# A four-layer network on one core: front, layer 0, expert weights and layer 1's rotation rearranged

### Which function is being tuned?

```python
xn = _layernorm(x)
# layer 0, branch 1: 8 chunks of 64 positions, F = 512, in order
def step(carry, x_chunk):
    a0, a1, a2, acc_loss = carry
    h = silu(x_chunk @ a0) * (x_chunk @ a2)
    out = h @ a1
    chunk_loss = mean((out - x_chunk) ** 2)
    decay = 1.0 - 0.001 * chunk_loss
    return (a0 * decay, a1 * decay, a2 * decay, acc_loss + chunk_loss), out
# layer 0, branch 2: each token goes to its top 4 of 64 experts
sel_val, sel_idx = top_k(sigmoid(xn @ expert_sel.T), 4)
out = sum over the 4 of sel_val * (relu(xn @ keys[e]) @ values[e])
x = x + branch1 + branch2
# layer 1: q and k are normalised, then rotated in pairs
out_r = tr * cos - ti * sin
out_i = tr * sin + ti * cos
...
# layers 2 and 3: a convolution, a mixture of 8 experts, a scan, an attention over heads
```

### What does the change do?

- Front: the loop runs one step longer and takes `choose` three batches behind instead of two; the four one-hot comparisons of a batch are one instruction; the second half's positions are copied from PSUM by ACT, and its picks are taken by DVE at the end of the first two chunks of the chunked product, where `name_experts` no longer waits behind one of them.
- Chunked product: three PSUM buffers each for the two products up instead of two, issued up to three ahead of the product down; the decay of a chunk is computed with one operation less behind the loss.
- Experts of layer 0: keys and values lie interleaved in `arena`, so that one copy brings both for a slot, and one call loads the expert numbers of all of an engine's slots of a group.
- Layer 1: the product of swapped pairs goes from GpSimd to DVE.

```diff
-                sp.dma_start(keys, A["L0_ffn_keys"].rearrange("e i h -> i e h")).then_inc(sem("experts0_in"), 16)
-                sp.dma_start(values, A["L0_ffn_values"].rearrange("e h o -> h e o")).then_inc(sem("experts0_in"), 16)
+                sp.dma_start(keys_values[:, :, 0, :], A["L0_ffn_keys"].rearrange("e i h -> i e h")).then_inc(sem("experts0_in"), 16)
+                sp.dma_start(keys_values[:, :, 1, :], A["L0_ffn_values"].rearrange("e h o -> h e o")).then_inc(sem("experts0_in"), 16)
...
+                for q in range(2):
+                    act.wait_ge(s("positions"), 3 + q)
+                    act.activation(positions1[:, q], POS[q][:], ACT.Copy).then_inc(s("positions1"), 1)
...
+            def pick(dve, h, k):
+                for q in range(2):
+                    n = (h * K0 + k) * 2 + q
+                    mine = slice(h * TH + q * TBH, h * TH + (q + 1) * TBH)
+                    if k == 0:
+                        if h:
+                            dve.wait_ge(s("positions1"), q + 1)
+                        else:
+                            dve.wait_ge(s("positions"), q + 1)
+                    if n:
+                        dve.wait_ge(s("placef"), n)
+                    position = positions1[:, q] if h else POS[q][:]
+                    dve.tensor_tensor(picked, hot[:, k, mine, :], position.rearrange("p (t e) -> p t e", e=E0), ALU.mult).then_inc(s("picked"), 1)
+                    dve.wait_ge(s("picked"), n + 1)
+                    dve.tensor_reduce(placef0[:, k, mine], picked, AX.X, ALU.add).then_inc(s("placef"), 1)
+                    dve.wait_ge(s("placef"), n + 1)
+                    dve.tensor_copy(place0[k][:, mine], placef0[:, k, mine]).then_inc(sem(f"places0_{h}"), 1)
...
-                    for k in range(K0):
-                        dve.tensor_tensor(hot[:, k, tiles_of(b), :], iota_bf[:].unsqueeze(1).broadcast_to([P, TPB, E0]),
-                                          idx_bf[:, k, :].unsqueeze(2).broadcast_to([P, TPB, E0]), ALU.is_equal).then_inc(s("hot"), 1)
-                    dve.wait_ge(s("hot"), K0 * (b + 1))
+                    dve.tensor_tensor(hot[:, 0:K0, tiles_of(b), :], iota_bf[:].unsqueeze(1).unsqueeze(1).broadcast_to([P, K0, TPB, E0]),
+                                      idx_bf[:].unsqueeze(3).broadcast_to([P, K0, TPB, E0]), ALU.is_equal).then_inc(s("hot"), 1)
+                    dve.wait_ge(s("hot"), b + 1)
...
-                for i in range(B + 2):
+                for i in range(B + 3):
                     if 1 <= i <= B:
                         invert(i - 1)
-                    if i >= 2:
-                        choose(i - 2)
+                    if i >= 3:
+                        choose(i - 3)
                     if 1 <= i <= B:
                         scale(i - 1)
                     if i == BH + 2:
                         lay_out(0)
-                        pick(0, 0)
-                        pick(0, 1)
+                        pick(dve, 0, 0)
                     if i == BH + 3:
-                        pick(0, 2)
-                        pick(0, 3)
+                        pick(dve, 0, 1)
+                        pick(dve, 0, 2)
+                    if i == BH + 4:
+                        pick(dve, 0, 3)
                 lay_out(1)
-                pick(1, 0)
                 name_experts()
-                for k in range(1, K0):
-                    pick(1, k)
...
+        H0, H2, DOWN, LOSS = PS[0:3], PS[3:6], PS[6], PS[7]
+        STEPS = NCH * FC
+
         def fast_pe(pe):
-            def up(c, f):
-                n = c * FC + f
-                if n >= 2:
-                    pe.wait_ge(sem("silu"), n - 1)
-                pe.matmul(PS[n % 2][:], W0[:, f * P:(f + 1) * P], chunk(xn, c), start=True, stop=True).then_inc(sem("h0"), 1)
-                if n >= 2:
-                    pe.wait_ge(sem("gated"), n - 1)
-                pe.matmul(PS[2 + n % 2][:], W2[:, f * P:(f + 1) * P], chunk(xn, c), start=True, stop=True).then_inc(sem("h2"), 1)
-
-            def down(c, f):
-                n = c * FC + f
+            def up(n):
+                if n >= STEPS:
+                    return
+                c, f = divmod(n, FC)
+                if n >= 3:
+                    pe.wait_ge(sem("silu"), n - 2)
+                pe.matmul(H0[n % 3][:], W0[:, f * P:(f + 1) * P], chunk(xn, c), start=True, stop=True).then_inc(sem("h0"), 1)
+                if n >= 3:
+                    pe.wait_ge(sem("gated"), n - 2)
+                pe.matmul(H2[n % 3][:], W2[:, f * P:(f + 1) * P], chunk(xn, c), start=True, stop=True).then_inc(sem("h2"), 1)
+
+            def down(n):
+                c, f = divmod(n, FC)
                 pe.wait_ge(sem("gated"), n + 1)
                 if f == 0 and c >= 1:
                     pe.wait_ge(sem("fast_added"), c)
-                m = pe.matmul(PS[4][:], W1[:, f, :], gated[:, n % 2, :], start=(f == 0), stop=(f == FC - 1))
-                m.then_inc(sem("down"), 1)
-
-            for c in range(NCH):
-                if c == 0:
-                    up(c, 0)
-                for f in range(FC):
-                    if f < FC - 1:
-                        up(c, f + 1)
-                    elif c < NCH - 1:
-                        up(c + 1, 0)
-                    down(c, f)
+                pe.matmul(DOWN[:], W1[:, f, :], gated[:, n % 2, :], start=(f == 0), stop=(f == FC - 1)).then_inc(sem("down"), 1)
+
+            def loss(c):
                 pe.wait_ge(sem("loss_p"), c + 1)
                 if c >= 1:
-                    pe.wait_ge(sem("decay_step"), c)
-                pe.matmul(PS[5][:, 0:1], ones_loss[:], loss_p[:], start=True, stop=True).then_inc(sem("loss"), 1)
+                    pe.wait_ge(sem("scale_d"), 1 + 2 * c)
+                pe.matmul(LOSS[:, 0:1], ones_loss[:], loss_p[:], start=True, stop=True).then_inc(sem("loss"), 1)
+
+            up(0)
+            up(1)
+            for n in range(STEPS):
+                if n == 0 or n % FC:
+                    up(n + 2)
+                down(n)
+                if n % FC == FC - 1:
+                    up(n + 3)
+                    loss(n // FC)
...
                 dve.scalar_tensor_tensor(as_chunk(miss), o, scale_d[:, 1:2], chunk(xn, c), ALU.mult, ALU.subtract).then_inc(sem("miss"), 1)
                 dve.scalar_tensor_tensor(chunk(xT, c), o, scale_d[:, 1:2], chunk(xT, c), ALU.mult, ALU.add).then_inc(sem("fast_added"), 1)
+                dve.tensor_scalar(decay_step[:], scale_d[:, 0:1], -LR, None, ALU.mult).then_inc(sem("decay_step"), 1)
                 dve.wait_ge(sem("loss"), c + 1)
-                dve.tensor_scalar(decay_step[:], PS[5][:, 0:1], -LR, 1.0, ALU.mult, ALU.add).then_inc(sem("decay_step"), 1)
                 dve.wait_ge(sem("decay_step"), c + 1)
                 dve.wait_ge(sem("fast_added"), c + 1)
-                dve.tensor_tensor(scale_d[:, 0:1], scale_d[:, 0:1], decay_step[:], ALU.mult).then_inc(sem("scale_d"), 1)
+                dve.scalar_tensor_tensor(scale_d[:, 0:1], LOSS[:, 0:1], decay_step[:], scale_d[:, 0:1], ALU.mult, ALU.add).then_inc(sem("scale_d"), 1)
                 dve.wait_ge(sem("scale_d"), 2 + 2 * c)
                 dve.tensor_tensor(scale_d[:, 1:2], scale_d[:, 0:1], scale_d[:, 0:1], ALU.mult).then_inc(sem("scale_d"), 1)
+                if c < K0 // 2:
+                    pick_places(dve, 1, 2 * c)
+                    pick_places(dve, 1, 2 * c + 1)
...
+                pair_now = xn[:].rearrange("p (r s c) -> p r s c", r=4, s=BL)
+                up_now, down_now = (pair_now[:, :, :, i * D:(i + 1) * D] for i in range(2))
+            slots_of = {"dve": (0, 3), "act": (3, 4)}
+            engine_of = {"dve": mybir.EngineType.DVE, "act": mybir.EngineType.Activation}
...
+                if half is not None:
+                    a, b = slots_of[who]
+                    _, chosen = nc.values_load_multi_w_load_instructions(row[0:1, bass.ds(n * G + a, b - a)], engines=[engine_of[who]],
+                                                                         min_val=0, max_val=E0 - 1)
+                    for j, e in zip(range(a, b), chosen):
+                        last = copy(pair_now[:, r % 4, j, :], arena[:, bass.ds(e * (2 * D), 2 * D)])
+                    last.then_inc(s(f"weights_{who}"), 1)
+                    return
...
                     dve.tensor_tensor(part_c, normed, table_c, ALU.mult).then_inc(s("part_c"), 1)
+                    if b:
+                        dve.wait_ge(s("rotated"), b)
+                    swapped = normed.rearrange("p t (w two) -> p (t w) two", two=2)[:, :, ::-1]
+                    dve.tensor_tensor(part_s.rearrange("p t (w two) -> p (t w) two", two=2), swapped,
+                                      table_s.rearrange("p t (w two) -> p (t w) two", two=2), ALU.mult).then_inc(s("part_s"), 1)
...
             def pool_prog(pool):
-                def swapped_part(b):
-
-                    if b == 0:
-                        pool.wait_ge(s("prep"), 1 + 4 * TPB + 2)
```

(35 more changed lines are left out.)

### What does the profiler show before the change?

The page is one execution under the profiler, slowest core; times in us unless marked ns, Lnnn a source line. Parts: engine busy times, 40 slices in busy tenths (PEclk is TensorE's granted clock), DMA queues, the critical chain, the costliest instruction groups (busy, mean ns, idle before and its releaser), DMA issues.

```text
span 1301.4 us, 19652 instructions
## 1 busy us (share of the span) xinstructions
PE 988.0 (76%) x5464; PEld 714.6 (55%) x5466; DVE 794.6 (61%) x2174; ACT 429.2 (33%) x879; POOL 460.0 (35%) x491
## 2 busy tenths in 40 slices
PE   6646886877777566676669478899768799998886
PEld 4532332767667434354446145699644588886443
DVE  3685334555455566776763523577646688886888
ACT  4221222444445233334433223333212223322322
POOL 2077777000440146665410071111270365661000
PEclk9557998899899866767777778899867799998999
DMA  9978511555575311111006061011110000000000
GB/s 295 283 181 243 186 50 57 167 161 162 159 200 166 95 25 38 39 39 35 17 1 194 1 206 54 23 56 53 40 49 9 1 1 2 1 1 1 25 17 25
DMA packets 166656, 109.19 MB, mean 84 GB/s; under 512 B 13153, under 2 KB 154817, under 8 KB 166578
## 3 DMA queue, kind: packets, MB, share of 16 engines
q1 hardware_dynamic: 155042, 85.64, 23.0%
q0 software_dynamic: 10592, 21.48, 5.8%
q10 hardware_dynamic: 944, 1.14, 0.3%
HBM read 56.71 MB, written 51.51 MB: 83 GB/s over the span
## 4 chain that ended last, share of the span: by engine, by line
PE 43%; DVE 15%; issue 9%; POOL 7%; DMA 5%; ACT 4%; POOLq 0%; ACTq 0%; SPq 0%; DVEq 0%
PE psum L1217 8%; PE psum L1228 7%; PE psum L2141 5%; POOL xtok L1106 4%; PE psum L2161 4%; DVE arena L2462 4%; PE psum L1207 2%; PE psum L2369 2%; DMA arena<-kernel_pad 2%; PE psum L2129 2%; POOL work L234 1%; PE psum L1231 1%; ACT work L1251 1%; DMA work<-Xs 1%; POOL arena L1763 1%
## 5 line engine op out<-in xcount | busy, mean ns | idle before, releaser
L1106 POOL DMA_INDIRECT xtok<-Ys,place x128 | 128.3, 1002 | 220.1 <-SPq L1190 107.9
L901 POOL DMA_INDIRECT Xs<-xtok,place x128 | 122.9, 960 | 98.1 <-DVE place L868 59.4
L1163 DVE COPY xn<-arena 128x128 f32 x384 | 71.4, 230 | 100.6 <-issue 93.3
L1217 PE MATMUL psum<-work,xn 128*128 128x128 f32 x512 | 74.8, 291 | 41.2 <-ACT work L1251 24.7
L1217 PEld LDWEIGHTS psum<-work,xn 128*128 128x128 f32 x512 | 64.5, 198 | 53.9 <-issue 31.1
L1257 ACT ACTIVATE work<-psum 128x512 f32<-128x512 f32 (+1 forms) x104 | 49.3, 474 | 133.8 <-PE psum L1228 92.2
L2369 PE MATMUL psum<-work,xn 128*128 128x512 f32 x128 | 66.8, 657 | 16.4 <-DVEq L2466 16.4
L2462 DVE SCALAR_TENSOR_TENSOR arena<-psum,arena 128x128 f32<-128x128 f32 x256 | 69.1, 343 | 4.1 <-DVE arena L2462 3.8
L2115 POOL TENSOR_TENSOR arena<-arena 128x640 f32<-128x640 f32 x32 | 40.5, 1284 | 83.7 <-ACT arena L2198 83.7
L1228 PE MATMUL psum<-xn,work 128*128 128x128 f32 x512 | 68.4, 278 | 0.0
L1346 PE MATMUL psum<-turnedT,xn 128*128 128x384 f32 x64 | 37.0, 724 | 40.9 <-DVE xn L1639 40.9
(11 more groups left out here) (404 smaller groups left out, 2262.8 us busy)
## 6 DMA issues: line engine op xcount, KB each, us to landing
Xs<-arena SPq DMA_DIRECT2D x32, 512.0 KB, 6.7
work<-Xs SPq DMA_DIRECT2D x64, 256.0 KB, 3.1
Ys<-work SPq DMA_DIRECT2D x64, 256.0 KB, 2.2
arena<-kernel_pad SPq DMA_DIRECT2D x8, 1024.0 KB, 6.7
Xs<-xtok,place POOLq DMA_INDIRECT x160, 2.2
Xs<-arena SPq DMA_DIRECT2D x10, 256.0 KB, 4.5
work<-Xs SPq DMA_DIRECT2D x40, 64.0 KB, 1.8
Ys<-work SPq DMA_DIRECT2D x40, 64.0 KB, 1.5
```

The source lines that it names most:

```text
L901: pool.indirect_dma_start(out=Xs0[h], out_offset=bass.IndirectOffsetOnAxis(ap=place0[k][:, t:t + 1], axis=0), in_=xtok[:, t, :], in_offset ...
L1106: pool.indirect_dma_start(out=got0[:, t % RING0, k, :], out_offset=None, in_=Ys0[t // TH], in_offset=bass.IndirectOffsetOnAxis(ap=place0[k ...
L1163: last = copy(now[:, r % 4, a:b, :].rearrange("p f d -> p (f d)"), weights[:, bass.ds(e * (FB * D) + (a - j * FB) * D, (b - a) * D)])
L1217: last = pe.matmul(PS[2 + r % 2][:, q * P:(q + 1) * P], up_now[:, r % 4, q, :], rowsT[:, r % 2, q // FB, :], start=True, stop=True)
```

### How long did it take before?

| | |
|---|---|
| Time, median of 3 runs | 1304.87 us (1304.81 to 1307.8) |
| Profiled execution, its own time | 1303.16 us |
| Its span | 1301.4 us |
| PE busy | 988.0 us (76%) |
| DVE busy | 794.6 us (61%) |
| ACT busy | 429.2 us (33%) |
| POOL (GpSimd) busy | 460.0 us (35%) |
| DVE's picks, both halves: product, sum and cast, 16 each | 10.9 + 11.0 + 3.3 us |
| GpSimd's fetches in layer 1's chain, from start to start | about 1.25 us |
| Shares of the chain that ended last: PE, DVE, issue, POOL | 43%, 15%, 9%, 7% |

### What was expected?

It took DVE's register loads to bound the experts, then PE, and a wait chain through GpSimd to bound layer 1. Savings 33 + 28 + 15 = 76 us, 1305 - 76 = 1229 us, range 1200 to 1260.

### Did it help?

New time over old: 0.927, so faster.

The changed kernel takes 1211.34 us (median of 4 runs, 1203.89 to 1216.3) against 1306.26 us for the kernel before: ratio 0.927, 95% interval 0.921 to 0.933, so about 95 us saved. The two profiled executions, with spans of 1301.4 and 1213.8 us (87.6 us less), show where. The boundaries are read from the chain that ended last: the last scaling of the chunked product, the first load of sorted rows of the experts, the landing of their last store, and the first product of the normalisation behind layer 1.

The account below looks back on a forecast made before the run.

Parts of the forecast that it names:

- The two large mechanisms: Experts of layer 0: DVE's register loads set the pace, 33 us saved; layer 1: waits pass through GpSimd, 28 us saved.
- The third term: Front, layer 0 and chunks: choice one batch later hides most idle time, third buffer returns some 6 us; together 15 us.
- the register loads and the six copies a group: Experts, DVE: copies, issue and relu make about 3.4 us, the whole group of 3.3 us, so register loads set the pace.
- 2.7 to 2.8 us a group: Experts after the change: PE sets the pace at 2.54 us, its joints not closing fully; 64 x 0.52 = 33 us saved.
- DVE's group, expected at 2.35 us: Experts after the change: some 0.75 us of copying, 0.7 of relu, about 0.9 of issue, below PE's 2.54 us.
- The term: Experts: 0.52 us saved on each of 64 groups, 33 us.
- a period of 25 us: Layer 1: period from 29.2 to about 25 us with the swapped product on DVE; seven periods, 28 us saved.
- The step for the front: Front: DVE busy 39.19 of 48 us; the router's choice one batch later hides most of the 9 idle us.
- Two steps for the chunks: Chunked product: second half's picks, about 12 us, only move into the first two chunks; a third buffer returns some 6 us.
- The picks were to move at no cost: First two chunks: the second half's picks, about 12 us, only move there, where PE runs little ahead.
- The third buffer: Chunks: PE busy 86.88 of 104 us and the loss chain remains; a third buffer should return some 6 us.

### Why the forecast held, and which terms were off

The forecast was 1229 us, in a range of 1200 to 1260: 76 us less, by 33 us in the experts, 28 in layer 1 and 15 in the front and the chunks. It measured 1211.3 us, 95 us less; the stages below are those of the profiled execution, 87.6 us less. The two large mechanisms were right and were undersized. The third term was oversized: the front gave more than forecast, and the chunks lost time.

**The main cause: DVE's register loads and copies no longer hold PE back (-43.8 us).** The step was that the register loads and the six copies a group, not PE, set the pace. With the expert numbers read one by one again the two halves took 202.1 us, 28.4 more than the change's 173.7; with two copies a slot 189.2 us, 15.5 more. The two make 43.9 us, the whole difference to the 217.5 us of before. PE's idle time before the products that need the copied weights tells the same: 41.2 us before, 1.6 after, 27.7 with the numbers one by one, 11.8 with two copies a slot. The profile puts 24.7 of the 41.2 us down to ACT, which copies the turned rows; but reading the numbers one by one leaves ACT's one slot a group as it is, and it brought most of the idle time back.

One figure came out right for another reason. I took PE's busy time before, 81.16 / 32 = 2.54 us a group, as what PE needs, and expected 2.7 to 2.8 us with the gaps between its pieces. The stage came to 173.7 / 64 = 2.71 us. But where no load of rows was late, PE was busy 14.00 of 14.00 us at full clock and a group took 2.25 us; the rest is in good part late rows, for which PE idles 17.2 us, 0.27 us a group. DVE's group, expected at 2.35 us, came to 2.24 there, with its 0.94 to 0.97 us of issue counted: DVE and PE stand level, and which of them sets the pace of that stretch is not shown. The term was too small because the sum took only 0.52 us off a group of about 3.3; with their ends the two halves gave 217.5 / 64 = 3.40 before, so that 0.69 us came off.

**Layer 1: GpSimd's in-order queue (-39.7 us).** The step was that GpSimd's product, waiting for a normalised batch, held the row fetches queued behind it in layer 1 (the product is that of the rotation's swapped pairs). With a bare wait at six of its eight places layer 1 took 227.0 us instead of 205.7. With a product of that size on GpSimd and no wait it took 214.7, because DVE became 10.3 us slower; with both, at all eight, it took 244.6, within the variation of the 245.4 of before. DVE's idle time for fetched rows was 30.4 us before, 17.4 with the bare wait, 23.4 with both, and is none with the change. I expected a period of 25 us, from about 21 us of DVE work and the moved product. It is 22.7 us, with DVE busy 87% of it, or 19.7 us. (Seven periods of 29.2 less 25 us make 29.4; the sum took 28.) What I undersized is what DVE gets back when GpSimd leaves its operands alone. Groups by line in layer 1, the product that DVE does itself, before (L1661) and after (L1688), and the moved product on DVE (L1692): busy and mean ns.

```profile
L1661 DVE TENSOR_TENSOR arena<-arena 128x1024 f32<-128x1024 f32 x8 | 22.3, 2785 | 0.0
```

```profile
L1688 DVE TENSOR_TENSOR arena<-arena 128x1024 f32<-128x1024 f32 x8 | 9.8, 1219 | 0.0
L1692 DVE TENSOR_TENSOR arena<-arena 128x1024 f32<-128x1024 f32 x8 | 9.8, 1219 | 0.0
```

DVE's own product fell by 12.5 us and the moved one cost 9.8 (1.22 us each, where I took 1.3): DVE took on work and became less busy, 162.75 us in the stage against 167.95. The Trainium skill, on its page "SBUF — State Buffer", section "SBUF: two separate sides", says that a DVE operation with two SBUF inputs and a GpSimd operation that reads SBUF take one pair of ports by turns, each for a whole instruction. The trace agrees: beside GpSimd's product DVE's instruction with two SBUF inputs took 1.60 us instead of 0.69 and ended 0.54 us behind it, while one with an input in PSUM kept its 0.66 us. Not only two inputs count: a DVE instruction that reads one tensor from SBUF went from 286 to 463 ns in the mean beside the product. The Trainium skill's "Perfetto Trace Analysis", section "Optimizing Scalar/DVE Operations", warns that moving work between these two may not help; here the move off GpSimd did, because it also freed the queue.

**Front and chunks (-7.8 us, not -15).** The first product up came 16.1 us earlier, the chunks took 8.3 us longer. The step for the front was that the router's choice, one batch later, hides most of some 9 us of DVE's idle time, read in the last 48 us of the front. Over the whole front it hid more. The line of the choice's first instruction in the kernel before; the last figures are DVE's idle time for a batch's scores from ACT, which came to 0.1 us after the change:

```profile
L808 DVE MAX8 top<-arena 128x8 f32<-128x64 f32 x32 | 4.8, 212 | 21.0 <-ACT arena L751 21.0
```

Part of the 21.0 us came back as other waits: before the first product up DVE's idle time fell from 41.5 to 30.9 us and its work from 62.5 to 56.7 us. Of the second half's picks, about 12 us, only one in four, 3.0 us, stood in the way of the first product up before. With all four put back in the front, behind the naming of the experts, that product came at 82.7 us, as early as without them. The front has two lengths: in the changed kernel and the six with one edit the first product up came at 82.6 or 82.7 us in three runs and at 87.6 to 88.7 us in four, the profiled run of the change among the four. In two of the three short ones, whose edits lie behind the chunks, the chunks ended at 205.5 and 206.0 us, 12 us earlier than before, and not 7.8. What makes the difference stays open.

Two steps for the chunks failed.

The picks were to move at no cost. With them put back in the front the chunks ended at 202.4 us, against 205.5 and 206.0 in the two runs whose fronts were alike: placed in the chunks they cost some 3.4 us more. PE idles 24.4 us for the gating product with the picks in the chunks and 20.7 us with them in the front.

The third buffer was to give 6 us. With it, the new order of the products and the shorter decay, which were not tried apart, the chunks gained nothing. The wait of PE for a chunk's loss is not shorter, it is only in one piece. PE in order of time at the end of a chunk, before and then after (start, length, what, idle before):

```profile
150.96 1.02 PE L937 MATMUL psum<-work,W 128*128 128x512 f32 x2
153.58 0.38 PE L952 MATMUL psum<-loss_p,ones_loss 128*128 128x1 f32 x2 [1.60 <-ACT work L964]
153.83 1.11 PE L927 MATMUL psum<-xn,W 128*128 128x512 f32 x2
154.77 1.02 PE L930 MATMUL psum<-xn,W 128*128 128x512 f32 x2
156.09 1.13 PE L937 MATMUL psum<-work,W 128*128 128x512 f32 x2 [0.30 <-DVE work L975]
```

```profile
156.80 1.02 PE L940 MATMUL psum<-xn,W 128*128 128x512 f32 x2
157.70 0.38 PE L953 MATMUL psum<-loss_p,ones_loss 128*128 128x1 f32 x2
160.08 1.87 PE L947 MATMUL psum<-work,W 128*128 128x512 f32 x2 [2.00 <-DVE work L986]
161.75 1.91 PE L937 MATMUL psum<-xn,W 128*128 128x512 f32 x2
```

Before, PE idled 1.60 and 0.30 us with two products up between. After, those products come ahead of the loss, and PE idles 2.00 us at once. In the rows shown the next products then take 1.87 and 1.91 us instead of 1.13 and 1.02. Stretches of the kernel after behind two such gaps: limits, length, busy us of PE, PEld, DVE, ACT and POOL with instructions, PE clock, DMA share, GB/s.

```profile
147.00:150.00 3.00, 2.75 (x7) 1.31 (x8) 1.49 (x3) 1.43 (x3) 2.22 (x3) 1.00 1.06 340
160.00:164.00 4.00, 3.92 (x5) 1.63 (x6) 1.31 (x3) 0.99 (x2) 3.08 (x4) 0.57 1.04 324
```

The granted clock behind the second gap is 0.57, near the lower level of 1.2 GHz; behind the first it stayed at 1.00. So chunks without picks take, from loss to loss, 12.8 and 14.5 us in turn, 13.7 on average, where each took 13.0 before. Over the last five losses the new order needs 64.4 us against 63.3. The pick that left the front (3.0 us), the picks' place (3.4) and the order (1.1) make 7.5 of the 8.3 us that the chunks became longer. That the join of the two gaps causes the fall of the clock is read from these rows and was not tried by itself.

### What carries over to other kernels?

An engine that reads half idle may still set the pace when the idle time stands before its own instructions as "issue": count register loads and the addressing of each instruction as its work, load all indices of a group at once, and copy in few, wide pieces. A computation in the same in-order queue as transfers holds every transfer behind it for as long as it waits for its input, so look at what stands in GpSimd's queue before counting its busy time. When work leaves GpSimd for DVE, take from DVE's bill the time that GpSimd cost it.

### What did the runs show that was not expected?

The gap in front of a group's copies grew with their number: 0.94 to 0.97 us before three copies with register addresses and 1.12 to 1.14 us before six in most groups, although the loads were the same. And one idle stretch of 2.00 us on PE was followed by the lower clock in every second chunk, where 1.60 and 0.30 us with work between were not: the chunks alternated between 12.8 and 14.5 us, in the changed kernel and with the picks in the front alike.
